# Two graph layers on one core: message-sum gathers written out over six slots, feed-forward weights prepared beside the normalisation

**Profile.** One profiled execution on the slowest core, in us unless ns is written; L12 is line 12 of the kernel. 1 busy time (PEld: TensorE's weight loads), 2 busy tenths in 40 slices (PEclk: granted clock), 3 DMA queues, 4 the chain that ended last, 5 costly groups with the idle time before them and its releaser, 6 DMA issues. The chain is left out here.

```text
span 3686.0 us, 66570 instructions
## 1 busy us (share of the span) xinstructions
PE 2557.8 (69%) x17122; PEld 2056.4 (56%) x17123; DVE 2198.5 (60%) x4412; ACT 1270.5 (34%) x2468; POOL 1303.7 (35%) x1005
## 2 busy tenths in 40 slices
PE   5515655477657999964777777649784544899997
PEld 4413434366545777743555555437653433799986
DVE  6533445554545888865777777665435775644455
ACT  0312210311122555532222222233437854344441
POOL 0024748378810000005888878730000111111115
PEclk9557965598866999977999999969887865899998
DMA  3224746233300000016777777700000001466643
GB/s 97 91 57 114 202 129 169 63 79 81 78 18 17 17 17 17 9 44 166 189 191 188 191 190 188 181 13 19 7 8 1 0 0 55 147 234 233 232 135 87
DMA packets 247851, 364.55 MB, mean 99 GB/s; under 512 B 118739, under 2 KB 174368, under 8 KB 243420
## 3 DMA queue, kind: packets, MB, share of 16 engines
q0 software_dynamic: 154752, 174.53, 19.7%
q1 hardware_dynamic: 80156, 177.00, 14.6%
q10 hardware_dynamic: 12864, 12.06, 1.1%
HBM read 314.79 MB, written 47.76 MB: 98 GB/s over the span
## 5 line engine op out<-in xcount | busy, mean ns | idle before, releaser
L714 POOL DMA_INDIRECT ms_got<-gather,ms_index x400 | 527.4, 1319 | 235.3 <-issue 119.4
L1645 POOL DMA_INDIRECT as_gkv<-gather_kv,as_index x340 | 461.5, 1357 | 110.6 <-issue 98.5
L766 PE MATMUL ms_total<-ms_got,ms_hot 125*125 125x256 f16 x1040 | 182.2, 342 | 199.4 <-DVE ms_hot L737 156.7
L766 PEld LDWEIGHTS ms_total<-ms_got,ms_hot 125*125 x1040 | 154.5, 175 | 231.9 <-issue 231.7
L1762 PE MATMUL as_total<-as_gkv,as_hot 125*125 125x264 f32 x850 | 223.3, 412 | 79.5 <-DVE as_summed L616 72.2
L1437 ACT ACTIVATE ex_h<-ex_up,ex_now 128x313 f32<-128x313 f32 (+1 forms) x320 | 195.8, 612 | 198.4 <-PE ex_up L519 191.2
L1637 POOL IOTA as_node<- 125x25 f32 x1 | 0.2, 156 | 656.6 <-POOLq L116 656.6
L1762 PEld LDWEIGHTS as_total<-as_gkv,as_hot 125*125 125x125 f32 x850 | 160.6, 197 | 120.9 <-issue 93.5
L2758 DVE CAST moe_hidden<-moe_h 128x256 f16<-128x256 f32 (+1 forms) x336 | 100.7, 300 | 199.5 <-ACT moe_h L2695 199.5
L2695 ACT ACTIVATE moe_h<-moe_up,wring 128x256 f32<-128x256 f32 (+1 forms) x336 | 163.2, 486 | 126.1 <-PE moe_up L519 84.0
L1737 PE MATMUL as_picked<-y_rows,as_pick 125*125 x1060 | 150.1, 291 | 47.6 <-issue 46.4
(11 more groups left out here) (454 smaller groups left out, 5956.7 us busy)
## 6 DMA issues: line engine op xcount, KB each, us to landing
wring<-wsplit SPq DMA_DIRECT2D x33, 2052.0 KB
as_dsts<-in_dst SPq DMA_DIRECT2D x83, 305.2 KB
wsplit<-mix_split SPq DMA_DIRECT2D x32, 512.0 KB, 4.9
mix_raw<-in_L_ffn_W1p SPq DMA_DIRECT2D x16, 512.0 KB, 7.5
mix_raw<-in_L_ffn_W2p SPq DMA_DIRECT2D x16, 512.0 KB, 10.2
results<-moe_made SPq DMA_DIRECT2D x32, 256.0 KB, 7.5
ms_got<-gather,ms_index POOLq DMA_INDIRECT x400
gather_kv<-qkv_out SPq DMA_DIRECT2D x5, 1250.0 KB
```

The costliest lines, as they stand in the source:

```text
L714: pool.indirect_dma_start(out=self.got[:, s, j, :], out_offset=None, in_=self.m.gather0, in_offset=bass.IndirectOffsetOnAxis(ap=self.index ...
L766: ins = pe.matmul(self.total[:, visit % 2, 0:C], self.hot[:, visit % RING, j, :], self.got[:, s, j, p * C:(p + 1) * C], start=(j + p == 0) ...
L1645: pool.indirect_dma_start(out=gkv[s][:, j, 0:2 * C], out_offset=None, in_=m.gather_kv, in_offset=bass.IndirectOffsetOnAxis(ap=index[:, s, ...
```

**Timings so far.**

| | us |
|---|---|
| median of 3 runs | 3692.67 (3691.15 to 3694.34) |
| profiled execution | 3687.74, span 3686.0 |
| TensorE busy | 2557.8 (69%) |
| VectorE busy | 2198.5 (60%) |
| GpSimd busy | 1303.7 (35%) |
| ScalarE busy | 1270.5 (34%) |

**Task.**

```python
def _L0_gnn_ref(x, W, edge_index):
    src, dst = (edge_index[0], edge_index[1])
    h = x @ W
    deg = jax.ops.segment_sum(jnp.ones_like(dst, dtype=h.dtype), dst, num_segments=N)
    deg_inv_sqrt = jnp.where(deg > 0, jax.lax.rsqrt(jnp.maximum(deg, 1)), 0.0)
    norm = deg_inv_sqrt[src] * deg_inv_sqrt[dst]
    msgs = h[src] * norm[:, None]
    out = jax.ops.segment_sum(msgs, dst, num_segments=N)
...
def _L0_mix_ref(x, ...):
    h = layernorm(x, ln1_g, ln1_b)
    xm = h @ Wx + bx
...
    q = jax.nn.softmax(xm @ Wq, axis=-1)
    k = jax.nn.softmax(xm @ Wk, axis=-2)
    v = xm @ Wv
    kv = jnp.einsum('bhnr,bhnd->bhrd', k, v)
    qkv = jnp.einsum('bhnr,bhrd->bhnd', q, kv)
...
    fx = attn + x
    h2 = layernorm(fx, ln2_g, ln2_b)
    m = jax.nn.gelu(h2 @ W1 + b1, approximate=False) @ W2 + b2
    return m + fx
...
    x = x + _L0_gnn_ref(xn, ...) + _L0_mix_ref(xn[None], ...)[0]
...
    x = x + _L1_gnn_ref(xn, src, dst, ...) + _L1_mix_ref(xn[None], ...)
# inside _L1_gnn_ref, after its attention sum:
    h = _layernorm(x, ln_g, ln_b)
    h = jax.nn.gelu(h @ W1.T + b1, approximate=False) @ W2.T + b2
    return x + h
```

**Modification.**

- The gathers are written out group by group instead of in loops, read their indices straight from the edge table, and go into six slots. A slot is released when TensorE has finished the group that used it. Four groups are issued in ln1, 37 in the mixer, four in ln2 and 35 in ff0.
- In ff0 VectorE makes a group's one-hots ahead of the first of four feed-forward units, and TensorE multiplies after the fourth. Before, VectorE made them after the second unit.
- The loops over chunks of TensorE (message phases) and of ScalarE and VectorE (mixer) are written out, and the expert weight splits are spread over both halves of the mixer.
- The mixer's weights are loaded during ln1. The feed-forward's weights are loaded, split and multiplied by the bias input inside the normalisation ahead of it, in layer 0 and layer 1.
- The hidden activations of the feed-forward lie in the memory of `y`, which is free by then.

```diff
 RINGW = 4
+AHEAD_GROUPS = 6
+LN1_GROUPS = 4
+MIX_GROUPS = 41
+LN2_GROUPS = 45
...
@@ -385,11 +390,18 @@
             @block.gpsimd
             def _(pool):
                 if ms is not None:
-                    ms.gather(pool, trip, range(SLOTS - 1))
+                    ms.gather(pool, range(MIX_GROUPS, LN2_GROUPS))
+
+            @block.sync
+            def _(sp):
+                if feed is not None:
+                    feed.load(sp)
 
             @block.vector
             def _(dve):
                 v = Chain(dve, s_v)
+                if feed is not None:
+                    feed.scaled(dve)
                 with dve.Fori(0, CHUNKS) as c:
                     for j in range(J):
                         ins = dve.bn_stats(stats[:, c * J + j, :], source[:, c * J + j, :])
...
                             .then_inc(s_low, 1)
+                if feed is not None:
+                    feed.low(dve, through)
 
             @block.scalar
             def _(act):
+                if feed is not None:
+                    feed.high(act)
                 act.wait_ge(s_mv, 1)
                 act.activation(sd[:, :], mv[:, 1, :], ACT.Sqrt, bias=m.eps[0:R, :]).then_inc(s_sd, 1)
                 with act.Fori(0, CHUNKS) as c:
...
 
             @block.tensor
             def _(pe):
+                if feed is not None:
+                    feed.shift(pe, through)
                 with pe.Fori(0, CHUNKS) as c:
...
@@ -474,7 +492,12 @@
             @block.gpsimd
             def _(pool):
                 ms.number(pool)
-                ms.gather(pool, 0, range(SLOTS - 1))
+                weights.zero(pool)
+                ms.gather(pool, range(LN1_GROUPS))
+
+            @block.sync
+            def _(sp):
+                weights.load(sp)
 
...
 
     def __init__(self, nc, m, ph):
         self.nc, self.m = nc, m
-        self.index = ph.sb("index", [R, SLOTS, J], I32)
-        self.got = ph.sb("got", [R, SLOTS, J, 2 * C], F16)
+        self.got = ph.sb("got", [R, AHEAD_GROUPS, J, 2 * C], F16)
...
-        self.s_node, self.s_index, self.s_zero = ph.sem("node"), ph.sem("index"), ph.sem("zero")
-        self.s_got = [ph.sem(f"got{s}") for s in range(SLOTS)]
+        self.s_node, self.s_free, self.s_zero = ph.sem("node"), ph.sem("free"), ph.sem("zero")
+        self.s_got = [ph.sem(f"got{s}") for s in range(AHEAD_GROUPS)]
...
@@ -706,19 +728,19 @@
         pool.iota(self.node[:, :], pattern=[[R, T]], base=0, channel_multiplier=0,
                   allow_small_or_imprecise_dtypes=True).then_inc(self.s_node, 1)
 
-    def gather(self, pool, trip, slots=range(SLOTS)):
-        for s in slots:
-            pool.wait_ge(self.s_index, trip * SLOTS + (s + 1))
-            pool.sem_inc(self.s_pace, 1)
+    def gather(self, pool, groups):
+        for g in groups:
+            s = g % AHEAD_GROUPS
+            if g >= AHEAD_GROUPS:
+                pool.wait_ge(self.s_free, g - AHEAD_GROUPS + 2)
+                pool.sem_inc(self.s_pace, 1)
             for j in range(J):
                 pool.indirect_dma_start(
                     out=self.got[:, s, j, :], out_offset=None, in_=self.m.gather0,
-                    in_offset=bass.IndirectOffsetOnAxis(ap=self.index[:, s, j:j + 1], axis=0)
+                    in_offset=bass.IndirectOffsetOnAxis(ap=self.m.edge_src[:, g, j:j + 1], axis=0)
                 ).then_inc(self.s_got[s], 16)
...
 
-    def spread(self, dve, trip, s):
-
-        g = trip * SLOTS + s
+    def spread(self, dve, g):
+
+
         first, count, before = group_bounds(dve, self.m, g)
         with dve.Fori(0, count) as k:
             visit = dve.snap(before + k)
@@ -741,21 +763,19 @@
                                      op0=ALU.add, op1=ALU.is_equal).then_inc(self.s_hot, 1)
             self.adder.add(visit, tile)
 
-        free = (s - 1) % SLOTS
         dve.wait_ge(self.s_total, before + 1)
+        dve.sem_inc(self.s_free, 1)
+        dve.wait_ge(self.s_added, before + count + 1)
         dve.sem_inc(self.s_pace, 1)
-        dve.wait_ge(self.s_added, before + count + 1)
-        nxt = self.m.edge_src[:, bass.ds(g + SLOTS - 1, 1), :].rearrange("p a j -> p (a j)")
-        dve.tensor_copy(self.index[:, free, :], nxt).then_inc(self.s_index, 1)
 
     def finish(self, dve):
         first, count, before = group_bounds(dve, self.m, G - 1)
         self.adder.finish(dve.snap(before + count), self.s_pace)
 
-    def products(self, pe, trip, s):
-        g = trip * SLOTS + s
+    def products(self, pe, g):
+        s = g % AHEAD_GROUPS
         first, count, before = group_bounds(pe, self.m, g)
-        pe.wait_ge(self.s_got[s], (trip + 1) * (16 * J))
+        pe.wait_ge(self.s_got[s], (g // AHEAD_GROUPS + 1) * (16 * J))
         pe.sem_inc(self.s_pace, 1)
         with pe.Fori(0, count) as k:
             visit = pe.snap(before + k)
@@ -767,6 +787,86 @@
...
+
+class MixerWeights:
+
+
+    def __init__(self, m, a, ph):
+        self.a = a
+        self.wx = ph.sb("wx", [128, CB, C])
...
+    def zero(self, pool):
+        pool.memset(self.wqv[:, :, :], 0.0).then_inc(self.s_zero, 1)
+        pool.memset(self.wk[:, :, :], 0.0).then_inc(self.s_zero, 1)
+
+    def load(self, sp):
+        a = self.a
+        sp.dma_start(self.wx[:, :, :], a["L0_mix_Wx"].rearrange("(b p) n -> p b n", p=128)).then_inc(self.s_w, 16)
+        sp.dma_start(self.wo[:, :, :], a["L0_mix_Wo"].rearrange("(b p) n -> p b n", p=128)).then_inc(self.s_w, 16)
+        sp.wait_ge(self.s_zero, 2)
+        for h in range(X8):
+            p = slice(HD * (h % 4), HD * (h % 4) + HD)
+            sp.dma_start(self.wqv[p, h // 4, KR * h:KR * h + KR], a["L0_mix_Wq"]).then_inc(self.s_w, 16)
+            sp.dma_start(self.wk[p, h // 4, KR * h:KR * h + KR], a["L0_mix_Wk"]).then_inc(self.s_w, 16)
+            at = X8 * KR + HD * h
+            sp.dma_start(self.wqv[p, h // 4, at:at + HD], a["L0_mix_Wv"]).then_inc(self.s_w, 16)
+        sp.wait_ge(self.s_w, 16 * (2 + 3 * X8))
+
+
+class FeedWeights:
+
+
+
+    def __init__(self, m, ph, W1, b1, W2, gain, bias_in):
+        self.W1, self.b1, self.W2, self.gain, self.bias_in = W1, b1, W2, gain, bias_in
+        self.w = ph.sb("w", [128, WALL])
+        self.w16 = ph.sb("w16", [128, 2, WALL], F16)
+        self.bias = ph.sb("bias", [128, FB])
+        self.gain_s = ph.sb("gain_s", [128, CB])
+        self.s_w, self.s_gain, self.s_high, self.s_through = (ph.sem(x) for x in ("w", "gain", "high", "through"))
+
...
+    def load(self, sp):
+        sp.dma_start(self.w[:, 0:CB * F].rearrange("p (b n) -> p b n", b=CB),
+                     self.W1.rearrange("(b p) n -> p b n", p=128)).then_inc(self.s_w, 16)
+        sp.dma_start(self.w[:, CB * F:].rearrange("p (b n) -> p b n", b=FB),
+                     self.W2.rearrange("(b p) n -> p b n", p=128)).then_inc(self.s_w, 16)
+
+    def scaled(self, dve):
+        dve.tensor_scalar(self.gain_s[:, :], self.gain, WS, None, ALU.mult).then_inc(self.s_gain, 1)
+
+    def high(self, act):
+        act.wait_ge(self.s_w, 32)
+        act.wait_ge(self.s_gain, 1)
+        for b in range(CB):
+            act.activation(self.w16[:, 0, b * F:(b + 1) * F], self.w[:, b * F:(b + 1) * F], ACT.Copy,
+                           scale=self.gain_s[:, b:b + 1])
+        act.activation(self.w16[:, 0, CB * F:], self.w[:, CB * F:], ACT.Copy, scale=WS).then_inc(self.s_high, 1)
+
+    def low(self, dve, through):
+        dve.wait_ge(self.s_high, 1)
+        dve.wait_ge(self.s_gain, 1)
+        for b in range(CB):
+            at = slice(b * F, (b + 1) * F)
+            dve.scalar_tensor_tensor(out=self.w16[:, 1, at], in0=self.w[:, at], scalar=self.gain_s[:, b:b + 1],
+                                     in1=self.w16[:, 0, at], op0=ALU.mult, op1=ALU.subtract)
+        dve.scalar_tensor_tensor(out=self.w16[:, 1, CB * F:], in0=self.w[:, CB * F:], scalar=WS,
+                                 in1=self.w16[:, 0, CB * F:], op0=ALU.mult, op1=ALU.subtract)
+        dve.wait_ge(self.s_through, 1)
+        dve.tensor_tensor(self.bias[:, :], through[:, 0:FB], self.b1, ALU.add)
+
+    def shift(self, pe, through):
+        pe.wait_ge(self.s_w, 32)
+        w1 = self.w[:, 0:CB * F].rearrange("p (b n) -> p b n", b=CB)
+        for f in range(FB):
+            for b in range(CB):
+                ins = pe.matmul(through[:, f:f + 1], w1[:, b, f * 128:(f + 1) * 128], self.bias_in[:, b:b + 1],
+                                start=(b == 0), stop=(b == CB - 1))
+        ins.then_inc(self.s_through, 1)
 
...
 
             @block.gpsimd
             def _(pool):
                 if ms is not None:
-                    ms.gather(pool, trip, range(SLOTS - 1, SLOTS))
-                    with pool.Fori(1, 2 * CHUNKS) as t:
-                        ms.gather(pool, trip + t)
-
-            @block.sync
-            def _(sp):
-                sp.dma_start(w1_32, W1.rearrange("(b p) n -> p b n", p=128)).then_inc(s_w, 16)
-                sp.dma_start(w[:, CB * F:].rearrange("p (b n) -> p b n", b=FB),
```

(126 more changed lines are left out.)

82 lines of the change are left out of this document (24 added, 58 removed).

**Estimate beforehand.** The prediction took GpSimd's gathers as the bound where the change acts. It summed 75 us (waits) + 8 (mixer weights) + 17 (layer 1 feed-forward) - 8 (longer normalisations) = 92 us, giving 3601 us, range 3572 to 3640.

**After the run.** Faster: a run takes 2.4% less time than it did.

The kernel after takes 3602.77 us, median of 4 runs (3593.05 to 3608.38), beside 3691.91 us (3691.05 to 3694.34) for the kernel before: a ratio of 0.9755, interval 0.9732 to 0.9777, or 89 us less. It is faster, as forecast, and 1.8 us from the predicted time. The profiled executions, 3608.38 us and 3687.74 us for the kernel before, differ by less: their spans are 3606.7 and 3686.0 us, 79.3 us apart.

What follows compares the result with a forecast made beforehand.

Steps and rivals of the forecast that it cites:

- The main cause: Where the change acts, GpSimd's gathers are the bound; starting them earlier or keeping them going was put at about 75 us.
- the gathers bind the mixer too: Mixer: of the other 64.7 us of index waits, mainly the mid-mixer pause, three more groups ahead fill 24 us.
- the pause in the middle of the mixer: Mixer, main part of the other 64.7 us of index waits; three more groups gathered ahead were to fill 24 us.
- GpSimd's idle time waiting for an index copy: Where the change acts, 114.9 us of GpSimd's idle time; removing index copies and using six slots was to save about 75 us.
- the mixer's start: Start of the mixer: a 13.4 us wait should all but go, and the 19.9 us weight wait gives 8 us beyond the rest.
- the gather's wait: Mixer's start: 13.4 us that should all but go, since a fourth group is gathered inside each normalisation.
- Moving load, split and bias into the normalisation: Both feed-forwards: 12 + 5 us before the first product; layer 0 inside the 36.8 us, layer 1 its own 17; normalisations lengthen 8 together.
- The predicted 36.8 us wait for ff0's first gather: Start of the first feed-forward: this 36.8 us wait should all but go, with a fourth group gathered inside the normalisation.
- the one-hots made ahead: One-hots made ahead of the feed-forward units: counted as nothing, 0 us.
- The way to the other side: Written-out code costs 0.3 us more issue on each of 385 gathers: 115 us come back, 3716 us; chance of slower 0.03.

**Why the time came out as predicted, and why its parts did not.**

The kernel takes 3602.8 us, 89 us less than before, where 92 us less was predicted. In the traces the gain has four large parts: the first feed-forward (ff0) itself, 24.8 us, by its gathers; the first half of the mixer, 24.5 us, in the main by the places of the expert-weight splits; the feed-forward weights prepared in the normalisation, 20.2 us in the two layers; and the earlier start of the mixer, 14.2 us. That the total came out within 2 us of the forecast is luck: 24 us were credited to a place where 1.8 us came, and 24.5 us came where nothing had been credited.

**The main cause, predicted: GpSimd's gathers end the first feed-forward, and they now start earlier and with more groups gathered ahead.** The prediction said that the gathers are the bound where the change acts. For the first feed-forward that is shown: with one gather in five left out, it fell from 332.8 to 287.1 us with TensorE's instructions unchanged. TensorE's granted clock was higher in that run, 0.89 in place of 0.84, and how much of the 46 us goes with it is open; but the clock alone cannot have done it. In the kernel after, up to the end of the last gather, 283.8 us after the first product, GpSimd worked or issued for 276.9 us, so a faster TensorE could have saved at most the other 6.9 us there, and from the last gather to the next stage the run took 5 us more, not less. The last gather ends at 1030.7 us before and 956.8 us after, and from there to the next stage it is 50 and 49 us.

Of the 24.8 us, 24.0 lie before the end of the last gather: two groups fewer are left for the stage (16.5 us of GpSimd's work), the first gather comes 4.6 us earlier, the later waits for a slot are 5.0 us shorter, and issue is 2.1 us more. With four slots in place of six the stage took 13 us more and the kernel 28 us more. What delays its start is hardly made up in it: with the feed-forward weights put back into the feed-forward its first product came 10 us later, and the stage still took 330.5 us. GpSimd issued 35 groups there for 225.0 us of work and 51.9 us of issue, while the DMA engines were busy for a share of 0.28. So the limit is the issuing engine and not the data. The Trainium skill, page "Perfetto Trace Analysis", section "What 'DMA-bound' means", counts the two as separate bounds, the 16 DMA engines and the issuing engine's sequencer; by that rule, this stage is bound in the second way, and the trace agrees.

**Wrong: that the gathers bind the mixer too.** The prediction credited 24 us to the pause in the middle of the mixer, since three more groups could be gathered across it. They were (GpSimd issued 14.92 us of gathers in the pause, none before), but pause and second half together went from 181.0 only to 179.2 us. TensorE had waited there for VectorE's one-hots and hardly for gathered rows. These are its waits in the second half before, window 518 to 662 us (waited in total, times, longest):

```profile
PE ms_total L766 <- DVE ms_hot L737: 36.3, 11, 5.0
...
PE ms_total L766 <- DMA ms_got<-gather,ms_index: 9.7, 3, 4.2
```

and in the kernel after, window 478 to 622 us, where no wait for gathered rows is left:

```profile
PE ms_total L786 <- DVE ms_hot L759: 64.2, 19, 6.1
```

The wait for rows went and the wait for one-hots grew: TensorE's idle time over pause and second half is 72.4 us before and 72.1 us after. With a fifth of the gathers left out the second half was still 152.0 us. The step that failed was to read GpSimd's idle time waiting for an index copy, 114.9 us, as time on the path in every stage. It was on the path only where the stage ends with the gathers.

**Missed: the first half of the mixer, 24.5 us, by where the expert-weight splits stand.** The prediction gave nothing for it. With the old order of the first half put back, six slots and all else kept, that half took 178.5 us in place of 156.4 (before: 180.9). With only the splits put back it took 174.8 us; with ten splits in the new places, as many as before, 156.9 us. In the old places ScalarE did two steps of a chunk back to back. The second needs raw weights whose load, by the program, can start only when VectorE has finished the first. ScalarE waited up to 17.1 us there, with the next chunk's projections behind it in its program, and VectorE's own part of that step waits for ScalarE's, with the next chunk's one-hots behind it. With only the splits put back, TensorE waited 54.7 us for one-hots in this half in place of 30.7. ScalarE's steps and VectorE's were moved together, and no run separates the two. This line of the waits of before, in the first half, shows ScalarE's (waited in total, times, longest):

```profile
ACT mix_split L676 <- DMA mix_raw<-in_L_ffn_W1p: 74.7, 5, 17.1
```

Spread out, one step between the projections and the key columns and one after, the same waits are 47.5 us, 9.8 at the longest:

```profile
ACT mix_split L699 <- DMA mix_raw<-in_L_ffn_W1p: 47.5, 7, 9.8
```

**Mis-sized: the mixer's start.** It was put at 13.4 us for the gather's wait and 8 us more for the weights, 21.4 us in all. The first product came 14.2 us earlier: TensorE had waited 19.94 us for weights, and now waits 6.17 us, for GpSimd's queue at the change of phase. The gather's wait of 13.4 us went too, but it was a consequence of the same late start, since the first group's products stand behind the projections; so some 7 us were counted twice. This is read from the traces alone. No run took the early mixer weights back by themselves.

**Mis-sized: the feed-forward weights.** Moving load, split and bias into the normalisation was put at 17 us in each layer (in layer 0 inside the 36.8 us that the first gather waited), less 8 us for both normalisations together. The traces show 9.5 us in layer 0 and 10.7 us in layer 1, where 13 us were expected in each. With the weights put back, these 10 and 11 us came back in the trace, and the kernel took 26 us more by its median. Of the 17.8 us between the start of the feed-forward and its first product in layer 0, 8.3 came back in the normalisation. VectorE's split, 4.8 us, now ends it, and ScalarE's square root, which every row waits for, comes behind the splits of the weights: VectorE waited 6.54 us for it. The predicted 36.8 us wait for ff0's first gather went down to 15.4 us, not to nothing, since the first release comes only with ff0's first one-hots.

**Left out: the one-hots made ahead.** The prediction counted nothing. With them made late again the kernel took 16 us more, of which ff0 9 us. Part is that a slot is released in the same function: the first gather of ff0 then came 7.8 us after the first product in place of 3.9. The other part of the 9 us goes with gathers that took longer, 231.8 us in place of 225.0 for the same 175. All of the surplus lies in gathers that ran beside an instruction of VectorE: 73 took over 1.25 us in place of 47, and none did beside which VectorE was idle.

**The way to the other side did not come.** The prediction's strongest rival was that written-out code costs more issue time. That time was 119.4 us before and 118.7 us after for 400 gathers.

The parts cannot be added: with four slots the kernel took 28 us more, with the old order of the first half 28, with late one-hots 16, with the feed-forward weights put back 26, and the early mixer weights gave 14 in the trace, 112 us in all for 89. One reason may be that what one part brings forward, another can no longer win; no run puts two parts back together to show it.

**What to carry to other kernels.**

Idle time of an engine that is busiest in one stage is worth its length only in the stages that end with that engine. Cut the trace at the stages and look at who waits for it in each, before a total of waits is credited. Where a background job with a load, a step on one engine and a step on another is woven into a loop, put its steps apart by about the time of its load: two of them back to back hold the engine, and with it the main work that stands behind them in its program, as the 18 us between the two runs with ten splits show. A buffer should be released as soon as its reader is done; if the release stands behind other work in a queue, moving that work moves the buffer's next use.

**What the runs showed of the hardware that was not expected.**

An indirect DMA of 125 rows holds GpSimd for 1.21 us in the median. In the first feed-forward it held it clearly longer only beside VectorE's work: in the kernel after, none of the 31 gathers beside which VectorE did nothing took more than 1.22 us, while 47 of the other 144 took over 1.25 us, 1.49 us in the mean. With the one-hots made late these long ones were 73, and the 175 gathers took 6.8 us more in all. Why some of VectorE's instructions lengthen a gather was not tested.

Loops against straight code made no difference to the issue: the gap is 0.30 us in both.

The granted clock of TensorE in the first feed-forward was 0.84 in the kernel after and 0.89 with a fifth of the gathers left out, where the same 1701 matmuls show 219.99 us busy in place of 237.90. So a part of the 46 us that this run gained may go with the clock and not with the gathers alone.
